# Weighing the values once per two units of attention instead of once per unit

### What does this kernel compute?

```python
# 8 batches, 512 rows of 256; 16 heads of 16; the context (mem, 512 rows) stands ahead of x as keys and values
q = layernorm(x) @ Wq
k, v = split(concatenate((mem, layernorm(x)), axis=1) @ Wkv)
dots = einsum('bhid,bhjd->bhij', q, k) * scale
dots = where(j_idx > i_idx + mem_len, -inf, dots)
attn = softmax(dots, axis=-1)
x = x + einsum('bhij,bhjd->bhid', attn, v) @ Wout + bout
...
# then a hard tree-routed feed-forward for q, k and v, and a second attention over them
```

### What does the change do?

`weigh` is no longer called in each unit. In an odd unit it is called twice in a row, for the unit before and for this one; in an even unit it isn't called. After a unit that carried a projection, the pair stands in the middle of the odd unit, as the single call did. The three tables of `probs` are counted through all batches (32 is no multiple of three), and ScalarE waits for the unit three numbers earlier to be weighed.

```diff
-                        tile = probs[:, u % 3, :, c:c + P]
+                        tile = probs[:, (UNITS * at[1] + u) % 3, :, c:c + P]
...
-                    own, u, later = at, u % UNITS, u // UNITS
+                    own, number, u = at, UNITS * at[1] + u, u % UNITS
...
-                        if h == 0 and (u >= 3 or later):
-                            act.wait_ge(pv_done, UNITS * (at[1] + later) + (u - 2 if u >= 3 else -1))
-                        act.activation(probs[:, u % 3, h, c:N], a_slot(own, ("e", u, h))[:, c:N], ACT.Exp,
+                        if h == 0 and number >= 3:
+                            act.wait_ge(pv_done, number - 2)
+                        act.activation(probs[:, number % 3, h, c:N], a_slot(own, ("e", u, h))[:, c:N], ACT.Exp,
...
-                                       probs[:, u % 3, h, c:N], start=(jt == 0), stop=(jt == JT - 1))
+                                       probs[:, (UNITS * b + u) % 3, h, c:N], start=(jt == 0), stop=(jt == JT - 1))
...
-                            if k == 1 and u - 1 in FRONT_AT:
+                            if k == 1 and u % 2 == 1 and u - 1 in FRONT_AT:
+                                weigh(at, u - 1)
                                 weigh(at, u)
...
-                        if u - 1 not in FRONT_AT:
+                        if u % 2 == 1 and u - 1 not in FRONT_AT:
+                            weigh(at, u - 1)
                             weigh(at, u)
```

### What does the profiler show before the change?

The page is one execution under the profiler, slowest core; times in us unless marked ns, Lnnn a source line. Parts: engine busy times, 40 slices in busy tenths (PEclk is TensorE's granted clock), DMA queues, the critical chain, the costliest instruction groups (busy, mean ns, idle before and its releaser), DMA issues.

```text
span 1307.4 us, 22703 instructions
## 1 busy us (share of the span) xinstructions
PE 1198.6 (92%) x8301; PEld 630.1 (48%) x8301; DVE 867.4 (66%) x1379; ACT 706.7 (54%) x1490; POOL 513.9 (39%) x723
## 2 busy tenths in 40 slices
PE   5698998899899999989998999899988999988998
PEld 5234354335435433543444354335324566657887
DVE  4776767687687777777776777777743333345776
ACT  3055756565565556566655656565663255544554
POOL 2412202334145242423432441424261466667770
PEclk9589999899999999999999999999989899998999
DMA  3860643725155325515250652544033899974552
GB/s 111 105 178 10 101 107 116 115 44 154 46 73 105 131 38 73 150 49 74 61 175 13 86 116 94 90 57 118 17 137 120 283 294 288 286 231 119 174 175 82
DMA packets 125213, 156.75 MB, mean 120 GB/s; under 512 B 13648, under 2 KB 105904, under 8 KB 124720
## 3 DMA queue, kind: packets, MB, share of 16 engines
q1 hardware_dynamic: 115072, 129.08, 40.1%
q0 software_dynamic: 9216, 25.18, 6.8%
q10 hardware_dynamic: 816, 1.05, 0.2%
HBM read 59.31 MB, written 57.93 MB: 90 GB/s over the span
## 4 chain that ended last, share of the span: by engine, by line
PE 64%; DVE 18%; ACT 5%; issue 4%; POOL 4%; SPq 2%; DMA 2%; DVEq 0%; POOLq 0%; ACTq 0%
PE ps_o L1139 11%; PE ps_a L1121 9%; DVE rowmax L827 9%; PE ps_d L1099 7%; PE ps_d L319 7%; PE ps_d L1101 4%; PE ps L1513 3%; PE ps L319 3%; PE ps L1504 3%; PE ps L1494 3%; POOL rows L357 3%; PE ps_a L319 3%; SPq L463 2%; DVE rest L861 2%; PE ps_d L326 2%
## 5 line engine op out<-in xcount | busy, mean ns | idle before, releaser
L827 DVE TENSOR_REDUCE rowmax<-ps_d 128x1 f32<-128x640 f32 (+3 forms) x512 | 506.2, 1019 | 103.1 <-PE ps_d L1102 96.8
L707 ACT ACTIVATE shared<-ps_a 128x512 f32<-128x512 f32 (+1 forms) x1020 | 457.7, 520 | 214.9 <-PE ps_a L1121 209.3
L1121 PE MATMUL ps_a<-qs,ks 98*128 98x512 bf16 (+1 forms) x1020 | 278.8, 346 | 6.7 <-ACT shared L707 6.5
L1099 PE MATMUL ps_d<-ks,qs 96*128 96x512 bf16 x512 | 204.0, 398 | 46.4 <-DVE rowmax L827 24.5
L1139 PE MATMUL ps_o<-shared,v_sb 128*17 128x512 f32 (+3 forms) x2048 | 234.6, 527 | 8.9 <-ACT pv_sb L763 4.7
L1121 PEld LDWEIGHTS ps_a<-qs,ks 98*128 98x128 bf16 x1020 | 78.4, 98 | 212.3 <-ACT shared L707 134.6
L1101 PE MATMUL ps_d<-ks,qs 96*128 96x128 bf16 (+3 forms) x512 | 158.1, 309 | 0.0
L641 POOL TENSOR_TENSOR carrier_p<-half 128x1 f32<-128x1 f32 x128 | 25.2, 197 | 323.9 <-ACT shared L707 323.8
L1102 PE MATMUL ps_d<-maskb,identb 128*128 128x128 bf16 x512 | 115.7, 226 | 0.0
L1464 DVE COPY o_out<-ps 128x512 f32<-128x512 f32 (+1 forms) x71 | 48.8, 688 | 97.8 <-PE ps L1517 97.8
L650 POOL TENSOR_TENSOR work<-rest,work 128x1024 bf16<-128x1024 f32 x24 | 51.2, 2132 | 158.2 <-DVE work L863 158.2
(11 more groups left out here) (174 smaller groups left out, 1688.5 us busy)
## 6 DMA issues: line engine op xcount, KB each, us to landing
ks<-work SPq DMA_DIRECT2D x192, 128.0 KB, 4.6
y_in<-sorted_in SPq DMA_DIRECT2D x70, 256.0 KB, 4.2
qs<-work SPq DMA_DIRECT2D x192, 64.0 KB, 4.4
sorted_in<-zeros SPq DMA_DIRECT2D x18, 512.0 KB, 4.1
sorted_in<-zeros SPq DMA_DIRECT2D x12, 640.0 KB, 6.5
sorted_out_q<-o_out SPq DMA_DIRECT2D x23, 256.0 KB, 4.4
sorted_out_k<-o_out SPq DMA_DIRECT2D x23, 256.0 KB, 4.6
sorted_out_v<-o_out SPq DMA_DIRECT2D x23, 256.0 KB, 3.7
```

What stands on the lines that cost most here:

```text
L707: act.activation(probs[:, u % 3, h, c:N], a_slot(own, ("e", u, h))[:, c:N], ACT.Exp, scale=SCALE1).then_inc(a_done, 1)
L827: dve.tensor_reduce(rowmax[:, h // HG, t, h % HG:h % HG + 1], s[:, 0:N + P * (t + 1)], AX.X, ALU.max, negate=True).then_inc(d_done, 1)
L1099: pe.matmul(s[:, 0:N], q, ks[0:SK, h, 0:N], start=True, stop=True)
L1121: pe.matmul(s[:, c:N], ks[0:SK + 2, HG * g + h, tiles(jt)], qs[0:SK + 2, HG * g + h, c:N], start=True, stop=True).then_inc(a_full, 1)
```

### How fast was the old version?

| what | value |
|---|---|
| time, median of 3 runs | 1308.67 us (1307.69 to 1309.01) |
| profiled execution, its own time | 1309.14 us |
| its span | 1307.4 us |
| TensorE busy | 1198.6 us (92%) |
| VectorE busy | 867.4 us (66%) |
| ScalarE busy | 706.7 us (54%) |
| GpSimd busy | 513.9 us (39%) |
| chain that ended last, by engine | TensorE 64%, VectorE 18%, ScalarE 5%, issue 4%, GpSimd 4% |
| chain, largest lines | `weigh` (L1139) 11%, `key_scores` (L1121) 9%, row maxima (L827) 9%, `row_scores` (L1099) 7% |

### What was expected?

The prediction took TensorE mostly to set the pace in the 256 attention units, busy 92% of the span. Minus 17, minus 5, plus 10 made about 12 us less: 1297 us, range 1284 to 1310.

### Did it help?

The edit cost 1.4% of the run time.

The kernel takes 1326.95 us (median of 4 runs, 1323.89 to 1330.47) against 1308.84 us before (4 runs): a ratio of 1.0144, 95% interval 1.0124 to 1.0163. The profiled execution took 1327.87 us, its span is 1326.1 us. In the profiles, the last weighing ends 21.0 us later than before (1012.0 against 991.0 us into the span); the two stages behind it take 2.3 us less (314.1 against 316.4 us). So all of the loss lies in the attention stage.

The account below looks back on a forecast made before the run.

Parts of the forecast that it names:

- the last term: TensorE's idle time before row scores, 46.4 us, grows by some 10 us where routing and projections load VectorE.
- The 17 us: Attention units: two bursts run on without a break lose one fixed part fewer, 128 times 0.13, about 17 us less.
- The saving per burst: Weighing on TensorE: of 0.20 us fixed per burst about 0.13 us is lost; a pair saves one such loss.
- The exponentials wait for nothing new: Attention units: the exponentials' table is free before their scores are written, so no wait is added; no time assigned.
- The 5 us before the weighing: Of TensorE's 8.9 us idle ahead of the weighing, 5 us comes back, as a pair's first unit is weighed later.
- The path to a slower kernel that the prediction named: Fixed 0.20 us paid per burst even back to back, starved VectorE loses 0.1 us more per pair; 1318 us; slower: 0.21.

### Why was the prediction wrong?

Forecast were 1297 us; measured were 1326.95, against 1308.84 before. The forecast took 17 us off for the fixed part of half the bursts and 5 us for waits before the weighing, and added 10 us of waits, because TensorE, in an even unit without its burst, would come back too early to the row scores, the tiles from which VectorE takes its maxima. The step that failed is the last term, the price of taking the burst out of the even units: it was put at 10 us, and the clock at nothing. In the profiles, the units around the projections of the next batch alone (units 8 to 13 of the 32 in a batch) took 23.4 us more. The 17 us failed as well: the pairs in all other units saved next to nothing.

- **Main cause: bursts were moved out of waits that they had filled.** In units 10 to 13, behind the two k projections of a batch, VectorE sets the pace with a subtraction, a cast and the row maxima. Before, the burst of the even unit ran inside TensorE's wait for VectorE: the second tile of row scores started 2.59 us after the unit's key scores with a burst among it, and it starts 2.59 us after them without one. The moved burst, which had cost nothing there, now stands behind the wait, and the pair takes 1.84 us where 0.98 us stood. These four units take 1.76 us more, 12.3 us in the seven batches that carry a projection, and that is the whole lengthening of a batch without a clock stretch. With units 8 to 13 weighed one by one and the other 13 pairs kept, the kernel took 1309.32 us, a ratio of 1.0008 (0.9993 to 1.0023) to before; with only units 10 to 13 one by one, 1316.1 us.
- **Second cause: the clock, which the prediction didn't consider.** Unit 8, ahead of the q projection, has three waits in a row without its burst, 1.84 us, and TensorE is granted half its clock for 3.41 us over the projection, in six of seven batches: 34.7 us for these projections instead of 25.2. Two more such stretches in units 10 to 13 cost 1.6 us each. With units 8 and 9 alone in a pair the kernel took 1315.12 us, a ratio of 1.0042 (1.0025 to 1.0059).
- **The saving per burst is there, but hardly reached the kernel.** It was forecast that of two bursts run on, one loses 0.13 us of fixed time. In the chain of waits a burst of one unit over 512 columns takes 0.98 us, one of two units 1.84 us, 0.12 us less than two bursts. But in a batch without a clock stretch TensorE's busy time as a whole fell by 0.53 us for 16 pairs, 0.03 each. The four pairs of units 0 to 7 gained 0.36 us, and the nine of units 14 to 31 lost 0.49: there TensorE's busy time fell by 0.07 us and its idle time grew by 0.56, and the largest new wait is for VectorE's maxima before the finished heads are turned (7.1 us over all batches, none before). The fall of the weighing's own busy time, 26.2 us, is no measure of the gain, since the key scores' rose by 12.5 us and part of it had overlapped with the next matmul before.
- **The waits were forecast in one place and came in several.** Some 10 us more were expected before the row scores. The idle time there went from 46.4 to 45.5 us, but with 4.8 us more for VectorE's subtraction and 4.7 us less for a transfer, which the forecast didn't have. More came before the key scores, from 6.7 to 21.0 us: ScalarE first copies a tile of 1024 columns for about 1.03 us, in units 10 and 12 a projection's, and scores that come up sooner, because no burst stands ahead of them, find their slot taken. "The exponentials wait for nothing new" was true of their tables and said nothing of this.
- **The 5 us before the weighing came back** (idle 8.9 to 2.4 us) and bought nothing: in unit 8 the wait of 0.68 us ahead of the burst is gone, and 0.95 us before the key scores stand in its place. The path to a slower kernel that the prediction named, near 1318 us, had VectorE right, but spread it over all pairs and had the fixed part of the burst paid in full.

The 21.0 us that the attention stage took longer in the profile are 15.4 us more in units 10 to 13 (12.3 for waits, the rest for the two clock stretches there), 8.0 more in units 8 and 9, 2.6 less in units 0 to 7, 1.7 less in units 14 to 31 and 1.8 more at the start and in the last batch. In units 14 to 31 two batches hide part of the loss: before, TensorE waited there 2.62 and 2.24 us for a transfer and then ran at half clock; after, those waits are gone. With units 10 to 13 alone in pairs, these two batches got back 7.1 us of the loss in the one profile, which accounts for most of the distance between the 6.3 us that this kernel lost and 12.3. How much the clock varies between executions is open.

### What carries over to other kernels?

Before moving work of the busiest engine, read what it stands next to: a burst that lies inside a wait for another engine may cost nothing there, and merged with a later one it costs its length less what the merging saves, here 0.86 us of 0.98. Measure the distance between two fixed events around it (here the key scores and the second row tile): if another engine's chain fills that distance, the work between is free. A gap that such filler used to split can besides be followed by a lower clock, as here in six of seven batches. And look for waits further on that swallow part of a delay: the sum of the parts, not the total alone, says what a move cost.

### What did the runs show of the hardware?

In unit 8 of batch 2, waits of 0.95, 0.63 and 0.26 us, none of them long, left TensorE 1.66 us of work in a stretch of 3.50 us, and 3.41 us at 1.2 GHz followed; with the burst between them, 2.54 us of work, the clock stayed at 2.4 GHz. The fall came in six of seven batches; in the seventh, with the same three waits, it did not come. One such stretch made the projection 1.59 us longer (4.58 against 2.99 us).
